# A graph layer on one Trainium2 core: two orders inside the tile loop, the exponential's place on ScalarE and the weighing's on VectorE

## The chip, the cores and the metric

The kernel runs on one core of a Trainium2 chip. Its engines are TensorE (PE; PEld is its weight load), VectorE (DVE), ScalarE (ACT), GpSimd (POOL) and SyncE (SP). Each works through its own instruction queue in the order of the program, and they meet through semaphores: an instruction raises a semaphore when it is done, and another engine's queue waits until the semaphore has a value. The metric is the device time of one execution in microseconds (us). The kernel before takes 1625.65 us, the median of three runs (1624.00, 1625.65 and 1627.71).

## The reference, cut to what matters

There are 3125 nodes with 16 features and 100,000 edges, sorted by their destination node. Of each edge, two 16x16 matrices are computed from its 16 attributes, and both are multiplied by the features of its source node. One of them, `e2`, goes through a softmax over all edges that end in the same node, separately for each of the 256 entries; the other, `e1`, is summed with these weights.

```
w_m = (efeat @ W_msg + b_msg).reshape(E, in_f, -1)
w_a = (efeat @ W_attn + b_attn).reshape(E, in_f, -1)
e1, e2 = w_m * h_src, w_a * h_src
seg_max = segment_max(e2, dst);  ex = exp(e2 - seg_max[dst])
ft = segment_sum(e1 * ex / segment_sum(ex, dst)[dst], dst).sum(axis=1)
out = layernorm(x + ft)
```

## The kernel before, in words

The edges of each node are cut into chunks of at most four (`SLOTS`), and a tile is 256 chunks: 128 partitions times two groups. There are 110 tiles (`TILES`). Everything between the setup (about the first 150 us) and the end (from about 1520 us) is one software pipeline over these tiles. Each engine has its own loop `for t in range(FIRST, LAST + 1)`, with t from -4 to 112, written out by hand; in each pass (an iteration, below) it does different stages of several tiles, in a fixed order.

The stages of a tile, with the lines that the profile names:

- `give_parts` (PE, L825): eight matmuls pick the edge attributes of the tile into `bank_t[0]` and `bank_t[1]`, four for each half. It stands in iteration t for tile t+2, and behind `turn_maxima(t)`.
- `copy_parts` (ACT, L677): two copies, one for each half, from `bank_t` to `partsT`. The first waits for the first four matmuls only.
- `give_features` (PE, L837 and L843), `copy_features` (ACT, L685): the source features. PE waits for the first of the two copies, since it writes into `bank_t[0]` again.
- `products` (PE, L856): the two 16x16 matrices of an edge, four steps j = 0 to 3 over two banks. `times_features` (DVE, L1106) multiplies them into the tile buffer `em`, also in four steps. `em` has four buffers (`RING`), so step 0 of tile t+1 waits until PE has summed tile t-3 (`sums_ready`).
- `max_slots` (DVE, L1131): the maximum of the slots, which needs all four steps of `times_features`; `max_chunks` (DVE, L1139): a second maximum, of what `max_slots` wrote.
- `turn_maxima` (PE, L788): four transposes into `bank_max`. It waits for `max_chunks` of its tile and for `shift` of the tile before, which reads the same bank.
- `run_forward` (DVE, L1116): a scan along the chunks. `turn_back` (PE, L798), `copy_forward` (ACT, L693), `pick_ends` (PE, L808), `copy_maxima` (ACT, L701): the maximum of the whole node comes back to each chunk.
- `shift` (DVE, L1149): `em` minus the maximum, 128x2048 values.
- `exponents` (ACT, L669): the exponential of the shifted half of `em`, 128x2048 values in place. In iteration t it treats tile t-1.
- `weigh` (DVE, L1124): the other half of `em` times the exponential, in two instructions (half 0 and half 1). In iteration t it treats tile t-1 and waits for its exponential.
- `row_places` (ACT, L632 and L636): four short instructions that make the selection matrix for the sums. `end_places` (L645, L649) and `select` (L658, L661) make two others.
- `sum_slots` (PE, L868): the sums over slots and chunks, in fp32, for two groups that take turns in one bank, `bank_sum`. Group 1 waits until ACT has copied group 0 out (`copy_sums`, L710).
- `part1`, `part2`, `part3` (ACT, L596, L608, L616) and `rest1`, `rest2` (DVE, L928, L939): the edge attributes of eight tiles ahead are split into three bf16 parts. This preparation (97 full and one partial block) stops some 20 tiles before the loop ends.

PE's order in an iteration, for the tile numbers see the listing:

```
turn_maxima(t)   give_parts(t + 2)   sum_slots(t - 2, 0, [0])   products(t + 1, 2)
give_features(t + 2)   products(t + 1, 3)   sum_slots(t - 2, 0, [1]), [2]   turn_back(t)
sum_slots(t - 2, 0, [3])   products(t + 2, 0)   pick_ends(t)   sum_slots(t - 2, 1, [0])
products(t + 2, 1)   sum_slots(t - 2, 1, [1, 2, 3])
```

SP's queue issues the loads and stores of the loop and waits for the same semaphores; POOL only gathers the source features (L538).

Of the kernel before, what the change touches and what calls it, by code (L numbers as in the profile page):

```python
# [67 lines left out]
def gnn_kernel(nc, feat_d, src_d, seg_rows_d, seg_last_d, x_d, w_d, b_d, out_d):  # L68
# [10 lines left out]
    with ExitStack() as ctx:  # L79
# [130 lines left out]
        def sums_bank(t, g):  # L210

            return bank_t[1] if t >= TILES - 2 and g == 1 else bank_sum
# [143 lines left out]
        def tile(t):  # L356
            return 0 <= t < TILES
# [7 lines left out]
        def since(eng, s, count):  # L365
            if count > 0:
                eng.wait_ge(s, count)
# [219 lines left out]
        def _(act):  # L587
            act.wait_ge(consts, 1)

            def part1(q):  # L590
                if not prep(q):
                    return
                u, n = q % PREP_RING, prep_rows(q)
                act.wait_ge(in_landed[u], 32 * (q // PREP_RING + 1))
                x = edge_feat[0:n, u, :].rearrange("p (e k) -> p e k", k=FEAT)
                nc.scalar.copy(split_part(q, n, 0, 3), bc(x, 2, [n, PREP_EDGES, 3, FEAT])).then_inc(in_part1, 1)  # L596
# [27 lines left out]
            def row_places(t):  # L624

                if not tile(t):
                    return
                act.wait_ge(chunk_cols, 2)
                since(act, sums_ready, 2 * (t - RING + 1))
                for g in range(GROUPS):  # L630
                    col = GROUPS * t + g
                    nc.scalar.activation(off_row[:, g, :], row_iota[:, :], ACT.Abs,  # L632
                                         bias=t_negrow[:, col:col + 1]).then_inc(row_off, 1)
                for g in range(GROUPS):
                    act.wait_ge(row_off, 2 * t + g + 1)
                    nc.scalar.activation(row_onehot[:, t % RING, g, :], off_row[:, g, :], ACT.Relu,  # L636
                                         bias=one_col[:, 0:1], scale=-1.0).then_inc(onehot_ready, 1)

            def end_places(t):

                if not tile(t):
                    return
                w = t % 2
                act.wait_ge(mask_landed[w], rounds(t, 2))
                nc.scalar.activation(off_diag[:, :], mask[:, w, 2 * WIDE:3 * WIDE], ACT.Abs,  # L645
                                     bias=minus_part[:, 0:1]).then_inc(end_off, 1)
                act.wait_ge(end_off, t + 1)
                since(act, max_back, t - 1)
                nc.scalar.activation(end_onehot[:, w, :], off_diag[:, :], ACT.Relu, bias=one_col[:, 0:1],  # L649
                                     scale=-1.0).then_inc(end_ready, 1)  # L650

            def select(t):

                if not tile(t):
                    return
                w = t % 2
                act.wait_ge(rel_landed[w], rounds(t, 2))
                nc.scalar.activation(off_sel[:, :], rel[:, w, :], ACT.Abs, bias=minus_part[:, 0:1]).then_inc(sel_off, 1)  # L658
                act.wait_ge(sel_off, t + 1)
                since(act, h_ready, t - 1)  # L660
                nc.scalar.activation(sel[:, w, :], off_sel[:, :], ACT.Relu, bias=one_col[:, 0:1],  # L661
                                     scale=-1.0).then_inc(sel_ready, 1)

            def exponents(t):
                if not tile(t):
                    return
                act.wait_ge(shifted, t + 1)
                e = em[:, t % RING, :, :, 0, :]
                nc.scalar.activation(e, e, ACT.Exp).then_inc(exp_done, 1)  # L669

            def copy_parts(t):
                if not tile(t):
                    return
                since(act, prod_ready, 4 * (t - 1))
                for half in range(2):
                    act.wait_ge(t_ready, 2 * t + half + 1)
                    nc.scalar.copy(partsT[0:PROWS, t % 2, half * BOTH:(half + 1) * BOTH],  # L677
                                   bank_t[half][0:PROWS, :]).then_inc(t_copied, 1)

            def copy_features(t):  # L680
                if not tile(t):
                    return
                act.wait_ge(h_ready, t + 1)
                since(act, times_h, 4 * (t - 1))
                nc.scalar.copy(h_rows[:, t % 2, :, :].rearrange("p g k -> p (g k)"),  # L685
                               bank_t[0][:, 0:GROUPS * SLOTS * FEAT]).then_inc(h_copied, 1)

            def copy_forward(t):
                if not tile(t):
                    return  # L690
                act.wait_ge(fwd_back, t + 1)
                since(act, max_back, t)
                nc.scalar.copy(chunk_fwd[:, :], bank_max[:, :]).then_inc(fwd_copied, 1)  # L693

            def copy_maxima(t):
                if not tile(t):
                    return
                act.wait_ge(max_back, t + 1)
                if t >= 2:
                    act.wait_ge(recmax_stored[t % 2], 16 * (t // 2))  # L700
                nc.scalar.copy(node_max[:, t % 2, :], bank_max[:, :]).then_inc(max_copied, 1)  # L701

            def copy_sums(t, g):
                if not tile(t):
                    return
                v = t % OUT_RING
                act.wait_ge(sums_ready, 2 * t + g + 1)
                if t >= OUT_RING:
                    act.wait_ge(rows_stored[v], 16 * (t // OUT_RING))
                nc.scalar.copy(sum_rows[:, v, g, :], sums_bank(t, g)[:, :]).then_inc(sums_copied, 1)  # L710

            for t in range(FIRST, LAST + 1):
                q = t + LEAD
                exponents(t - 1)
                copy_parts(t + 2)
                part1(q)
                copy_features(t + 2)
                copy_forward(t)
                row_places(t)
                copy_sums(t - 2, 0)  # L720
                copy_maxima(t)
                end_places(t + 1)
                select(t + 3)
                part2(q - 1)
                part3(q - 2)
                copy_sums(t - 2, 1)
# [185 lines left out]
        def _(v_eng):  # L912
# [184 lines left out]
            def times_features(t, j):  # L1097
                if not tile(t):
                    return
                v = t % RING  # L1100
                if j == 0:
                    v_eng.wait_ge(h_copied, t + 1)
                    since(v_eng, sums_ready, 2 * (t - RING + 1))
                v_eng.wait_ge(prod_ready, 4 * t + j + 1)
                h = h_rows[:, t % 2, :, FEAT * j:FEAT * (j + 1)]
                V.tensor_tensor(em[:, v, 2 * j:2 * j + 2, :, :, :].rearrange("p s i m o -> p s i (m o)"),  # L1106
                                bank_prod[j % 2][:, :, :].rearrange("p s (i x) -> p s i x", i=FEAT),
                                bc(h, 3, [P, GROUPS, FEAT, 2 * FEAT]), ALU.mult).then_inc(times_h, 1)

            def run_forward(t):  # L1110
                if not tile(t):
                    return
                v_eng.wait_ge(mask_landed[t % 2], rounds(t, 2))
                v_eng.wait_ge(maxT_ready, t + 1)
                since(v_eng, fwd_back, t)
                V.tensor_tensor_scan(fwd_max[:, :], mask[:, t % 2, 0:2 * WIDE], bank_max[:, :], CUT, ALU.add,  # L1116
                                     ALU.max).then_inc(fwd_done, 1)

            def weigh(t, half):
                if not tile(t):  # L1120
                    return
                v_eng.wait_ge(exp_done, t + 1)
                m = em[:, t % RING, 4 * half:4 * half + 4, :, 1, :]
                V.tensor_tensor(m, m, em[:, t % RING, 4 * half:4 * half + 4, :, 0, :], ALU.mult).then_inc(weighted, 1)  # L1124
# [26 lines left out]
            for t in range(FIRST, LAST + 1):  # L1151
                q = t + LEAD
                times_features(t + 1, 0)
                times_features(t + 1, 1)
                run_forward(t)
                times_features(t + 1, 2)
                times_features(t + 1, 3)
                weigh(t - 1, 0)
                max_slots(t + 1)
                weigh(t - 1, 1)  # L1160
                max_chunks(t + 1)
                shift(t)
                rest1(q)
                rest2(q - 1)
# [126 lines left out]
```

## Time and profile before

| | |
|---|---|
| Median of three runs | 1625.65 us |
| Profiled execution, its own time | 1624.55 us |
| Its span, first to last instruction | 1622.8 us |
| DVE busy | 1492.2 us (92% of the span) |
| PE busy | 1305.2 us (80%) |
| ACT busy | 1021.2 us (63%) |
| POOL busy | 971.9 us (60%) |
| Mean granted TensorE clock | 0.976 of full speed |

All rows come from the profiled execution. A row of a timeline gives the start in us, the duration in us, the engine, the line of the kernel and the operation, the tile written and the tiles read, with their shapes, and how many instructions in a row the entry stands for (x2). Behind it, in brackets, stands how long the engine was idle before it and what the profile takes for the releaser; "issue" means that the profile shows nothing that it waited for. An instruction of DVE or ACT often starts before the recorded end of the one in front of it, so the distance between two starts is what an instruction costs its engine, and the duration is a little longer. In this text that distance is called the pitch. Each iteration of the loop shows once in each engine's timeline.

### The profile page before, as it was taken

The page shows a single profiled execution, that of the slowest core. Times are in us where ns is not written, and L with a number is a line of the kernel's source. Part 1 is how long each engine was busy: PE and PEld are TensorE (multiplying, and loading weights), DVE is VectorE, ACT ScalarE, POOL GpSimd, SP SyncE. Part 2 cuts the span into 40 slices and gives each one's busy share as a digit, 9 for nine tenths or more (in the row PEclk, how much of TensorE's full clock was granted, in tenths as well). Part 3 has the DMA queues.
Part 4 walks back from the last instruction along what each step waited for, and adds up shares of the span by engine and source line. Part 5 has one row for each costly group of instructions (what it writes and reads, how often), then busy time and mean ns, then how long its engine had stood idle before and what let it go on. Part 6 is the DMA issues. An engine that isn't in the chain of part 4 may idle for free. (4 is left out here: it accounts for less than half of the span.)

```text
span 1622.8 us, 20981 instructions
## 1 busy us (share of the span) xinstructions
PE 1305.2 (80%) x5657; PEld 673.7 (42%) x5657; DVE 1492.2 (92%) x1519; ACT 1021.2 (63%) x2091; POOL 971.9 (60%) x878
## 2 busy tenths in 40 slices
PE   0004899999999999999999999999999999999930
PEld 0002444444444444444444444444444444444420
DVE  7616999999999999999999999999999999999858
ACT  1003676777677776777677777777677766666445
POOL 5777777777677777776777777777777200000064
PEclk9999899999999999999999999999999999999965
DMA  4314444444444444444444444444444432222152
GB/s 109 89 19 118 106 132 127 122 124 132 122 125 116 124 131 124 122 124 130 123 125 116 130 127 127 118 124 131 124 122 120 119 98 88 82 82 85 53 144 76
DMA packets 175997, 182.89 MB, mean 113 GB/s; under 512 B 48245, under 2 KB 131546, under 8 KB 175881
## 3 DMA queue, kind: packets, MB, share of 16 engines
q1 hardware_dynamic: 142217, 159.14, 31.2%
q0 software_dynamic: 33664, 22.42, 9.7%
q8 instruction: 47, 0.77, 0.2%
q14 instruction: 69, 0.57, 0.1%
HBM read 92.56 MB, written 88.73 MB: 112 GB/s over the span
## 5 line engine op out<-in xcount | busy, mean ns | idle before, releaser
L538 POOL DMA_INDIRECT split<-x_parts,edge_src x784 | 873.9, 1115 | 325.8 <-issue 221.2
L868 PE MATMUL bank_sum<-em,row_onehot 128*128 128x512 f32 x1744 | 853.7, 602 | 28.8 <-ACT sum_rows L710 28.8
L1106 DVE TENSOR_TENSOR em<-bank_prod,h_rows 128x1024 f32<-128x1024 f32 x440 | 515.3, 1212 | 39.6 <-issue 33.1
L868 PEld LDWEIGHTS bank_sum<-em,row_onehot 128*128 128x128 f32 x1744 | 304.1, 189 | 262.4 <-issue 229.7
L1124 DVE TENSOR_TENSOR em<-em 128x1024 f32<-128x1024 f32 x220 | 267.3, 1216 | 3.5 <-ACT em L669 3.5
L856 PE MATMUL bank_prod<-w_rows,partsT 100*128 100x512 bf16 x880 | 267.8, 386 | 1.6 <-DVE em L1106 1.5
L1149 DVE TENSOR_TENSOR em<-em,bank_max 128x2048 f32<-128x2048 f32 x110 | 250.5, 2277 | 2.2 <-ACT node_max L701 2.2
L710 ACT COPY sum_rows<-bank_sum 128x512 f32<-128x512 f32 x218 | 125.7, 576 | 167.1 <-PE bank_sum L868 167.1
L693 ACT COPY chunk_fwd<-bank_max 128x512 f32<-128x512 f32 x110 | 64.5, 586 | 237.2 <-PE bank_max L798 237.2
L669 ACT ACTIVATE em<-em 128x2048 f32<-128x2048 f32 x110 | 210.4, 1913 | 1.8 <-DVE em L1149 1.7
L538 POOL DMA_INDIRECT rec<-sums,rec_from_i x4 | 4.0, 1000 | 277.5 <-DMA sums<-sum_rows 276.6
L856 PEld LDWEIGHTS bank_prod<-w_rows,partsT 100*128 100x128 bf16 x880 | 79.4, 100 | 188.4 <-issue 148.3
L1131 DVE TENSOR_TENSOR max<-em 128x1024 f32<-128x1024 f32 x110 | 133.9, 1218 | 0.1
L1116 DVE TENSOR_TENSOR_SCAN fwd_max<-mask,bank_max 128x512 f32<-128x512 bf16 x110 | 133.0, 1209 | 0.9 <-issue 0.9
L677 ACT CAST partsT<-bank_t 96x512 bf16<-96x512 f32 x220 | 116.0, 579 | 3.9 <-PE bank_t L825 3.9
L808 PE MATMUL bank_max<-chunk_fwd,end_onehot 128*128 128x256 f32 x440 | 114.2, 381 | 0.2 <-ACT chunk_fwd L693 0.2
L808 PEld LDWEIGHTS bank_max<-chunk_fwd,end_onehot 128*128 128x128 f32 x440 | 83.4, 190 | 24.2 <-ACT chunk_fwd L693 2.5
L596 ACT CAST split<-edge_feat 128x384 bf16<-128x384 f32 x98 | 51.0, 521 | 61.5 <-DMA edge_src<-in_src 61.5
L837 PE MATMUL bank_t<-big,flag 8*128 8x128 bf16 x110 | 24.8, 226 | 76.3 <-ACT partsT L677 67.9
L788 PEld LDWEIGHTS bank_max<-ident,chunk_max 128*128 128x128 f32 x440 | 55.1, 142 | 67.8 <-issue 53.1
L798 PEld LDWEIGHTS bank_max<-ident,fwd_max 128*128 128x128 f32 x440 | 55.3, 142 | 58.4 <-issue 57.2
L825 PE MATMUL bank_t<-sel,rec 128*96 128x128 bf16 x880 | 68.9, 222 | 13.0 <-ACT sel L661 13.0
(194 smaller groups left out, 1241.5 us busy)
## 6 DMA issues: line engine op xcount, KB each, us to landing
sums<-sum_rows SPq DMA_DIRECT2D x110, 512.0 KB, 3.0
rec<-split_records SPq DMA_DIRECT2D x220, 144.0 KB, 2.2
split_records<-split SPq DMA_DIRECT2D x97, 288.0 KB
mask<-tile_table SPq DMA_DIRECT2D x110, 192.0 KB, 3.3
split<-x_parts,edge_src POOLq DMA_INDIRECT x784
rel<-tile_table SPq DMA_DIRECT2D x110, 64.0 KB, 2.9
edge_feat<-in_features SPq DMA_DIRECT2D x97, 64.0 KB
flag<-tile_table SPq DMA_DIRECT2D x110, 2.0 KB
```

Source lines behind the costliest of these rows:

```text
L538: return nc.gpsimd.indirect_dma_start(out, None, src, bass.IndirectOffsetOnAxis(idx, 0))
L669: nc.scalar.activation(e, e, ACT.Exp).then_inc(exp_done, 1)
L677: nc.scalar.copy(partsT[0:PROWS, t % 2, half * BOTH:(half + 1) * BOTH], bank_t[half][0:PROWS, :]).then_inc(t_copied, 1)
L710: nc.scalar.copy(sum_rows[:, v, g, :], sums_bank(t, g)[:, :]).then_inc(sums_copied, 1)
L808: mm = nc.tensor.matmul(bank_max[:, g * ATT:(g + 1) * ATT], end_onehot[:, t % 2, g * P:(g + 1) * P], chunk_fwd[:, g * ATT:(g + 1) * ATT], ...
L856: mm = nc.tensor.matmul(bank_prod[j % 2][:, g, :], partsT[:, t % 2, k * P:(k + 1) * P], w_rows[:, :], start=True, stop=True)
L868: mm = nc.tensor.matmul(sums_bank(t, g)[:, :], row_onehot[:, t % RING, g, :], em[:, t % RING, s * GROUPS + g, :, :, :].rearrange("p i m o ...
L1106: V.tensor_tensor(em[:, v, 2 * j:2 * j + 2, :, :, :].rearrange("p s i m o -> p s i (m o)"), bank_prod[j % 2][:, :, :].rearrange("p s (i x) ...
L1116: V.tensor_tensor_scan(fwd_max[:, :], mask[:, t % 2, 0:2 * WIDE], bank_max[:, :], CUT, ALU.add, ALU.max).then_inc(fwd_done, 1)
L1124: V.tensor_tensor(m, m, em[:, t % RING, 4 * half:4 * half + 4, :, 0, :], ALU.mult).then_inc(weighted, 1)
L1131: V.tensor_tensor(max4[:, :, :, :], em[:, v, 0:4, :, 0, :], em[:, v, 4:8, :, 0, :], ALU.max).then_inc(max_half, 1)
L1149: V.tensor_tensor(e, e, bc(m, 1, [P, SLOTS, GROUPS * FEAT, FEAT]), ALU.subtract).then_inc(shifted, 1)
```

## The change

On ScalarE two things move. `copy_parts(t + 2)` goes ahead of `exponents(t - 1)`, and `copy_sums(t - 2, 0)` goes ahead of `row_places(t)`. On VectorE the two `weigh` instructions move up: the first from behind the fourth multiplication to right behind the scan, the second from between the two maxima to between the third and the fourth multiplication. No instruction is added or removed, and no wait is changed.

```diff
             for t in range(FIRST, LAST + 1):
                 q = t + LEAD
+                copy_parts(t + 2)
                 exponents(t - 1)
-                copy_parts(t + 2)
                 part1(q)
                 copy_features(t + 2)
                 copy_forward(t)
+                copy_sums(t - 2, 0)
                 row_places(t)
-                copy_sums(t - 2, 0)
                 copy_maxima(t)
 ...
                 times_features(t + 1, 0)
                 times_features(t + 1, 1)
                 run_forward(t)
+                weigh(t - 1, 0)
                 times_features(t + 1, 2)
+                weigh(t - 1, 1)
                 times_features(t + 1, 3)
-                weigh(t - 1, 0)
                 max_slots(t + 1)
-                weigh(t - 1, 1)
                 max_chunks(t + 1)
                 shift(t)
```

## Rows read from the trace of the kernel before

**Rows 1.** VectorE's timeline, one iteration in the middle of the loop.
```profile
805.27 2.35 DVE L1106 TENSOR_TENSOR em<-bank_prod,h_rows 128x1024 f32<-128x1024 f32 x2 [0.23 <-issue]
807.55 1.21 DVE L1116 TENSOR_TENSOR_SCAN fwd_max<-mask,bank_max 128x512 f32<-128x512 bf16 x1
...
810.92 1.23 DVE L1124 TENSOR_TENSOR em<-em 128x1024 f32<-128x1024 f32 x1
...
814.94 2.27 DVE L1149 TENSOR_TENSOR em<-em,bank_max 128x2048 f32<-128x2048 f32 x1
817.14 0.28 DVE L928 TENSOR_TENSOR in_rest<-edge_feat,split 128x128 f32<-128x128 f32 x1
...
817.84 2.35 DVE L1106 TENSOR_TENSOR em<-bank_prod,h_rows 128x1024 f32<-128x1024 f32 x2 [0.22 <-issue]
```

**Rows 2.** VectorE's timeline, two iterations after the preparation has ended.
```profile
1320.99 2.35 DVE L1106 TENSOR_TENSOR em<-bank_prod,h_rows 128x1024 f32<-128x1024 f32 x2 [0.64 <-issue]
...
1333.56 2.35 DVE L1106 TENSOR_TENSOR em<-bank_prod,h_rows 128x1024 f32<-128x1024 f32 x2 [0.64 <-issue]
```

**Rows 3.** TensorE's waits, 300 to 1300 us: total us, times, longest us.
```profile
PE bank_t L837 <- ACT partsT L677: 51.4, 78, 0.7
PE bank_sum L868 <- ACT sum_rows L710: 19.8, 79, 0.3
```

**Rows 4.** TensorE's timeline, around the same iteration's start.
```profile
802.44 2.74 PE L868 MATMUL bank_sum<-em,row_onehot 128*128 128x512 f32 x6
...
808.14 0.22 PE L837 MATMUL bank_t<-big,flag 8*128 8x128 bf16 x1 [0.66 <-ACT partsT L677]
```

**Rows 5.** ScalarE's timeline, the same iteration.
```profile
805.22 0.59 ACT L710 COPY sum_rows<-bank_sum 128x512 f32<-128x512 f32 x1 [1.39 <-PE bank_sum L868]
805.70 1.91 ACT L669 ACTIVATE em<-em 128x2048 f32<-128x2048 f32 x1
807.51 1.05 ACT L677 CAST partsT<-bank_t 96x512 bf16<-96x512 f32 x2
808.46 0.52 ACT L596 CAST split<-edge_feat 128x384 bf16<-128x384 f32 x1
...
813.43 0.59 ACT L701 COPY node_max<-bank_max 128x512 f32<-128x512 f32 x1
```

**Rows 6.** VectorE's timeline, the first tiles of the loop.
```profile
149.34 1.23 DVE L1106 TENSOR_TENSOR em<-bank_prod,h_rows 128x1024 f32<-128x1024 f32 x1 [6.10 <-PE bank_prod L856]
150.59 1.22 DVE L1131 TENSOR_TENSOR max<-em 128x1024 f32<-128x1024 f32 x1
151.85 0.69 DVE L1139 TENSOR_TENSOR chunk_max<-max 128x512 f32<-128x512 f32 x1
...
172.74 2.27 DVE L1149 TENSOR_TENSOR em<-em,bank_max 128x2048 f32<-128x2048 f32 x1
...
188.73 2.35 DVE L1106 TENSOR_TENSOR em<-bank_prod,h_rows 128x1024 f32<-128x1024 f32 x2 [0.64 <-issue]
```

**Rows 7.** TensorE's timeline, the first tiles of the loop.
```profile
162.91 0.63 PE L788 MATMUL bank_max<-ident,chunk_max 128*128 128x128 f32 x4 [2.90 <-DVE em L1149]
163.38 0.61 PE L825 MATMUL bank_t<-sel,rec 128*96 128x128 bf16 x8
...
175.16 1.09 PE L788 MATMUL bank_max<-ident,chunk_max 128*128 128x128 f32 x4 [3.76 <-DVE em L1149]
176.03 1.06 PE L825 MATMUL bank_t<-sel,rec 128*96 128x128 bf16 x8
```

**Rows 8.** ScalarE's timeline, the last tiles.
```profile
1531.82 1.91 ACT L669 ACTIVATE em<-em 128x2048 f32<-128x2048 f32 x1
```

**Rows 9.** VectorE's timeline, the last tiles.
```profile
1533.76 2.36 DVE L1124 TENSOR_TENSOR em<-em 128x1024 f32<-128x1024 f32 x2 [3.48 <-ACT em L669]
```

**Rows 10.** TensorE's timeline, the last tiles.
```profile
1525.05 1.02 PE L868 MATMUL bank_sum<-em,row_onehot 128*128 128x512 f32 x2
...
1527.62 3.67 PE L868 MATMUL bank_sum<-em,row_onehot 128*128 128x512 f32 x8 [0.60 <-ACT sum_rows L710]
```

## The prediction, made before the changed kernel was run

> **What bounds the kernel now.** I read VectorE's timeline first, because VectorE is the busiest engine, and compared an iteration with preparation to one without. With preparation the iteration takes 817.84 - 805.27 = 12.57 us [rows 1]; without `rest1` and `rest2`, which are some 0.40 us of VectorE work, it takes 1333.56 - 1320.99 = 12.57 us, and the idle time in front of L1106 has grown from 0.23 to 0.64 us [rows 2]. An engine that loses work and doesn't get faster isn't the bound, in spite of its 92%. Over the 42 iterations from 805.27 to 1333.56 the mean is 12.58 us, and this is the number that I compare with.
>
> So I asked what releases L1106 at 805.27. Its first step needs the buffer of `em` that PE has just summed, and PE's last sums end at 802.44 + 2.74 = 805.18 [rows 4]; the profile writes "issue", but this is the release. PE in turn loses time at two places in each iteration: 51.4 / 78 = 0.66 us for `partsT` and 19.8 / 79 = 0.25 us for `sum_rows` [rows 3]. That closes a loop of PE and ACT: PE's sums end (805.18), ACT copies them (805.22), then takes the exponential (805.70), only then copies the parts (807.51) [rows 5], and PE, waiting for the first of the two copies, goes on at 808.14 [rows 4] and works, but for the second wait, until its sums end again. The loop is 12.57 us long. VectorE alone would need less: 0.30 us less with preparation (817.14 plus two pitches of 0.20 is 817.54, and the next iteration starts at 817.84 [rows 1]), that is 12.27, and 0.40 less again without it, 11.87.
>
> **The change, part by part.** ScalarE: with the parts copied ahead of the exponential, PE finds `partsT` ready, and its wait of 0.66 us goes. With the sums of group 0 copied ahead of `row_places`, the wait of 0.25 us goes too. PE gets at least 0.91 us of slack per iteration: its own work is below 12.57 - 0.91 = 11.66 us. The price is a `copy_maxima` some 0.2 us later, since `row_places` is now done nearer to it; it is hidden, because `copy_maxima` ended at 813.43 + 0.59 = 814.02 [rows 5] and `shift`, which waits for it, started at 814.94 [rows 1]. Without that cover of 0.92 us each tenth would go on the path. The loads and stores on SP's queue, and POOL's gathers, have their rings of buffers and move by less than a microsecond; I price them at nothing.
>
> What is late next is the exponential. It used to wait for nothing but ACT's turn; now it stands behind copies that wait for `give_parts`, which on PE stands behind `turn_maxima`, which waits for `shift` of the tile before. At the same time `weigh`, which waits for the exponential, is three instructions earlier on VectorE. Those two moves meet, and a new loop closes through all three engines. Its links, from the start of `shift`:
>
> - `shift` itself: 2.28 us (2.27 in [rows 1]).
> - From its end to PE's transposes: `shift` of 172.74 ends at 175.01, PE starts at 175.16 [rows 6, 7]: 0.15, and at the end of the same view's other case 0.14. I take 0.14.
> - Transposes to `give_parts`: 163.38 - 162.91 = 0.47 us at the clock of 2.4 GHz [rows 7]; 0.87 us at 1.2 GHz (176.03 - 175.16).
> - `give_parts` to the first copy: the first four of eight matmuls. Eight take 0.61 us [rows 7]; by their mean duration of 0.22 the starts lie 0.056 apart, so the fourth ends after 0.39 us, and ACT needs 0.04 more, as it did behind the sums (805.18 to 805.22). 0.43 us. Bounds: 0.39 below, and above the whole eight with release, 0.65. The second copy, half a us later, is never the one that waits.
> - The two copies: 808.46 - 807.51 = 0.95 us [rows 5].
> - The exponential and its release: 1531.82 + 1.91 = 1533.73, and `weigh` starts at 1533.76 [rows 8, 9]: 1.94 us.
>
> Together 6.21 us from the start of `shift` to `weigh`. From there to the next `shift`, on VectorE: in the order before, from the iteration's start to `shift` 814.94 - 805.27 = 9.67 us; the first `weigh` now starts at the place where the scan's successor stood, 807.55 - 805.27 = 2.28 plus a pitch of (810.92 - 807.55) / 3 = 1.12, that is 3.40 us after the iteration's start [rows 1]. Remaining: 6.27 us, if nothing got dearer.
>
> It gets dearer, and this is the second cost. `max_slots` needs the fourth multiplication, and `max_chunks` needs `max_slots`; the `weigh` instructions stood between each of these pairs, and now none does. An instruction with an independent one in front of it has a pitch of 1.12 to 1.14 us against a duration of 1.21 to 1.23: its start overlaps the end of the other. The first tile of the loop, where there is nothing to weigh yet, shows the new neighbours: 150.59 - 149.34 = 1.25 and 151.85 - 150.59 = 1.26 us [rows 6]. Each of the two pairs costs 0.11 to 0.12 us more, 0.23 us together. So 6.50 us. (The Trainium skill, "VectorE: DVE Perf Modes", section "The DRAIN you can't avoid", says that the next operation doesn't start until the pipe is empty in any case, and that a semaphore between two VectorE operations costs nothing extra. The rows disagree: 1.13 against 1.26 us. By the page the 0.23 would be 0, which is rival A.)
>
> The new loop is 6.21 + 6.50 = 12.71 us. VectorE on its own would now need 12.27 + 0.23 = 12.50 with preparation and 12.10 without; PE less than 11.66. The loop through the exponential is the longest: it decides, with and without preparation. Against 12.58 that is 0.13 us more per iteration, and the iterations from tile 3 to tile 107, the last one in which parts are copied, are 104: +13.5 us.
>
> The ends of the loop. At the start, in iteration 1, the exponential is ready 162.77 + 0.14 + 0.47 + 0.43 + 0.95 + 1.94 = 166.70, where `weigh` could start at 163.09 + 3.40 = 166.49; with the 0.23 its `shift`, at 172.74 before [rows 6], comes 0.44 later. In iteration 2 PE runs at 1.2 GHz: transposes 0.40 longer, the parts 0.23 (0.66 for 0.43), so 13.35 us instead of 12.71. The kernel before loses time there too (its iteration 3 starts only at 188.73 [rows 6]); `shift` of tile 3, at 188.73 + 9.67 = 198.4 before, comes at 172.74 + 0.44 + 13.35 + 12.71 = 199.2: +0.85 us. At the end, iteration 108 has no parts to copy, the loop is open, and VectorE's 12.10 hold instead of 12.57: -0.47. In the last iteration the group-0 sums end at 1525.05 + 1.02 = 1526.07; ACT can copy them from 1526.11, needs 0.59 [rows 5], and PE goes on 0.14 later, at 1526.84 instead of 1527.62 [rows 10]: -0.78. All sums behind it move with it.
>
> Sum: 13.5 + 0.85 - 0.47 - 0.78 = +13.1 us. The profiled execution took 1624.55 us, so 1637.7. That execution lay 1.1 us below the median of the runs, well inside their spread of 3.7; I take 1638.
>
> **The rivals.** About 0.2% (3.3 us) is what a measurement of this kernel can tell from no change, which is 0.03 us per iteration.
>
> A, faster: neighbours that depend on each other cost nothing more in the full loop. Place: the two pairs in front of `max_slots` and `max_chunks`; price 0 instead of 0.23. The loop is then 12.48 us, 0.10 below the old one: 104 x -0.10 = -10.4, with the ends some -12: 1613. It decides as soon as the loop is priced 0.13 too high, from whatever link. Against it: both pairs are measured, at 1.25 and 1.26. Chance 7%.
>
> B, no change: the links come out between 12.55 and 12.61, a tenth below my sum; 1625. The old and the new loop lie so near each other that a few links with 0.02 less do it. Chance 8%.
>
> C, faster: the exponential comes in time and VectorE is the bound. 87 iterations with preparation gain 0.08, 17 without it gain 0.48, and the end 0.8: -16, 1609. It needs 0.2 us less in the loop than I find. Chance 3%.
>
> D, much slower: PE's idle time is now in one piece of some 1.2 us in front of the transposes, where before it lay in two pieces, and the granted clock falls. Behind idle times of 2.90 and 3.76 us the transposes ran at 0.63 and at 1.09 us [rows 7]: once at each level. Behind the 0.60 us of [rows 10] nothing slowed. If PE came to the transposes at 1.2 GHz each time, the loop would be 0.64 longer: 104 x 0.77, 1705. Chance 3%.
>
> My own case, the loop between 12.62 and 12.80 us: 79%.
>
> **How the numbers follow.** The predicted time is that of my own case, 1638, whose own range is 1628 to 1647. Slower by over 0.2%: 79 + 3 = 82%. Within: 8%. Faster: 7 + 3 = 10%. The range reaches down over B to 1620, since B is near, and up to 1647, where the upper bound of the `give_parts` link (0.22 x 104 = 23 us more) is taken in for less than half; A, C, D and the rest of that bound stay out, less than 2 in 10.
>
> **What would show it.** In the profile after: the waits of PE for `partsT` and `sum_rows` gone or near nothing, and a wait of about a us for `shift` (L1149) in front of L788 in its place; VectorE idle by some 0.2 us in front of the first L1124 with preparation and 0.6 without, released by ACT L669, and no idle time at L1106; pitches of 1.25 in front of L1131 and L1139; iterations of 12.71 us that are as long with preparation as without. It would be wrong if L1124 never waits (then C), if the pitches in front of the maxima stay 1.13 (A), or if L788 takes 1.1 us (D).

## The result and the profile after

The changed kernel takes 1649.53 us, the median of four runs (1649.21 to 1650.58); the kernel before, beside it, 1625.18 (1624.00 to 1627.71). The ratio is 1.0149, with a 95% interval of 1.0131 to 1.0166: slower by 24.35 us. The forecast was slower by 13, to 1638, with a range up to 1647. So the direction was right, the size was 1.9 times too small, and the time lies outside the range.

VectorE's timeline of the changed kernel, one iteration in the middle; it answers to [rows 1].

```profile
802.39 2.28 DVE L1149 TENSOR_TENSOR em<-em,bank_max 128x2048 f32<-128x2048 f32 x1
804.59 0.28 DVE L928 TENSOR_TENSOR in_rest<-edge_feat,split 128x128 f32<-128x128 f32 x1
804.79 0.28 DVE L939 TENSOR_TENSOR in_rest<-in_rest,split 128x128 f32<-128x128 f32 x1
804.99 2.35 DVE L1106 TENSOR_TENSOR em<-bank_prod,h_rows 128x1024 f32<-128x1024 f32 x2
807.26 1.21 DVE L1116 TENSOR_TENSOR_SCAN fwd_max<-mask,bank_max 128x512 f32<-128x512 bf16 x1
808.67 1.22 DVE L1124 TENSOR_TENSOR em<-em 128x1024 f32<-128x1024 f32 x1 [0.20 <-ACT em L669]
...
812.08 1.22 DVE L1106 TENSOR_TENSOR em<-bank_prod,h_rows 128x1024 f32<-128x1024 f32 x1
813.33 1.22 DVE L1131 TENSOR_TENSOR max<-em 128x1024 f32<-128x1024 f32 x1
814.58 0.69 DVE L1139 TENSOR_TENSOR chunk_max<-max 128x512 f32<-128x512 f32 x1
815.19 2.28 DVE L1149 TENSOR_TENSOR em<-em,bank_max 128x2048 f32<-128x2048 f32 x1
```

The iteration is 815.19 - 802.39 = 12.80 us. The idle time at L1106 is gone, and an idle time of 0.20 stands in front of the first `weigh`, released by the exponential. The two maxima start 1.25 us behind the instruction that they depend on. After the preparation has ended, the iteration is just as long, 1340.26 - 1327.46 = 12.80 us, and the wait has grown to 0.60, as it must when VectorE isn't the bound:

```profile
1327.46 2.28 DVE L1149 TENSOR_TENSOR em<-em,bank_max 128x2048 f32<-128x2048 f32 x1
...
1333.73 1.23 DVE L1124 TENSOR_TENSOR em<-em 128x1024 f32<-128x1024 f32 x1 [0.60 <-ACT em L669]
...
1340.26 2.28 DVE L1149 TENSOR_TENSOR em<-em,bank_max 128x2048 f32<-128x2048 f32 x1
```

The waits in the same stretch, 300 to 1300 us, first VectorE's and then TensorE's; each is the whole answer, where the kernel before had [rows 3].

```profile
DVE em L1124 <- ACT em L669: 15.7, 78, 0.2
```

```profile
PE bank_max L788 <- DVE em L1149: 85.1, 78, 1.1
```

PE no longer waits for `partsT` or `sum_rows`. It waits 1.09 us in one piece for `shift`, in front of the transposes. ScalarE and TensorE in the same iteration; these answer to [rows 5] and [rows 7].

```profile
805.76 1.07 ACT L677 CAST partsT<-bank_t 96x512 bf16<-96x512 f32 x2 [1.41 <-PE bank_t L825]
806.72 1.92 ACT L669 ACTIVATE em<-em 128x2048 f32<-128x2048 f32 x1
```

```profile
804.82 0.63 PE L788 MATMUL bank_max<-ident,chunk_max 128*128 128x128 f32 x4 [1.09 <-DVE em L1149]
805.28 0.61 PE L825 MATMUL bank_t<-sel,rec 128*96 128x128 bf16 x8
```

Every link of the new loop can be read here: `shift` ends at 804.67, the transposes start at 804.82, `give_parts` at 805.28, the copies at 805.76, the exponential at 806.72, and it ends at 808.64, 0.03 before `weigh`.

To see where the 24.6 us between the two spans (1622.8 and 1647.4) arise, I set `shift` of the same tiles side by side. Tiles 3, 107 and 108 of the kernel before:

```profile
198.38 2.28 DVE L1149 TENSOR_TENSOR em<-em,bank_max 128x2048 f32<-128x2048 f32 x1
...
1506.58 2.28 DVE L1149 TENSOR_TENSOR em<-em,bank_max 128x2048 f32<-128x2048 f32 x1
...
1519.15 2.28 DVE L1149 TENSOR_TENSOR em<-em,bank_max 128x2048 f32<-128x2048 f32 x1
```

And tiles 1, 3, 107 and 108 of the changed kernel, with the two waits of the first tiles:

```profile
167.84 1.22 DVE L1124 TENSOR_TENSOR em<-em 128x1024 f32<-128x1024 f32 x1 [0.86 <-ACT em L669]
...
174.37 2.28 DVE L1149 TENSOR_TENSOR em<-em,bank_max 128x2048 f32<-128x2048 f32 x1
...
181.31 1.23 DVE L1124 TENSOR_TENSOR em<-em 128x1024 f32<-128x1024 f32 x1 [0.86 <-ACT em L669]
...
200.65 2.28 DVE L1149 TENSOR_TENSOR em<-em,bank_max 128x2048 f32<-128x2048 f32 x1
...
1532.34 2.28 DVE L1149 TENSOR_TENSOR em<-em,bank_max 128x2048 f32<-128x2048 f32 x1
...
1544.43 2.28 DVE L1149 TENSOR_TENSOR em<-em,bank_max 128x2048 f32<-128x2048 f32 x1
```

| part | forecast | measured |
|---|---|---|
| up to `shift` of tile 3 | +0.85 | 200.65 - 198.38 = +2.27 |
| 104 iterations, tile 3 to 107 | +13.5 (12.71 against 12.58) | (1532.34 - 200.65) - (1506.58 - 198.38) = +23.49 (12.805 against 12.579) |
| iteration 108, loop open | -0.47 | 12.09 - 12.57 = -0.48 |
| the last sums | -0.78 | the last L710 starts at 1570.57, before at 1546.07: +24.50 behind +25.28, so -0.78 |

### The profile page after: what moved, and what is told of

It reads as the page before. It is cut to its first block and busy times, and to the rows that moved or that the text cites. A ratio compares the mean times of both kernels' runs of the same rounds, so it can differ in the third digit from the quotient of the medians.

```text
span 1647.4 us, 20981 instructions
## 1 busy us (share of the span) xinstructions
PE 1306.8 (79%) x5657; PEld 652.9 (40%) x5657; DVE 1513.5 (92%) x1519; ACT 1037.5 (63%) x2091; POOL 950.3 (58%) x878
## 5 line engine op out<-in xcount | busy, mean ns | idle before, releaser
L538 POOL DMA_INDIRECT split<-x_parts,edge_src x784 | 853.5, 1089 | 365.2 <-issue 218.0
L868 PE MATMUL bank_sum<-em,row_onehot 128*128 128x512 f32 x1744 | 843.5, 596 | 0.8 <-ACT sum_rows L710 0.8
L1106 DVE TENSOR_TENSOR em<-bank_prod,h_rows 128x1024 f32<-128x1024 f32 x440 | 525.5, 1215 | 6.3 <-PE bank_prod L856 6.3
L868 PEld LDWEIGHTS bank_sum<-em,row_onehot 128*128 128x128 f32 x1744 | 313.4, 190 | 199.4 <-issue 162.7
L1149 DVE TENSOR_TENSOR em<-em,bank_max 128x2048 f32<-128x2048 f32 x110 | 250.7, 2279 | 2.6 <-ACT node_max L701 2.6
L710 ACT COPY sum_rows<-bank_sum 128x512 f32<-128x512 f32 x218 | 127.8, 586 | 130.8 <-PE bank_sum L868 130.8
L788 PE MATMUL bank_max<-ident,chunk_max 128*128 128x128 f32 x440 | 70.5, 284 | 123.5 <-DVE em L1149 122.5
L856 PEld LDWEIGHTS bank_prod<-w_rows,partsT 100*128 100x128 bf16 x880 | 63.4, 98 | 230.5 <-issue 128.6
L1131 DVE TENSOR_TENSOR max<-em 128x1024 f32<-128x1024 f32 x110 | 134.8, 1225 | 3.7
L788 PEld LDWEIGHTS bank_max<-ident,chunk_max 128*128 128x128 f32 x440 | 46.9, 143 | 211.2 <-issue 209.3
L1139 DVE TENSOR_TENSOR chunk_max<-max 128x512 f32<-128x512 f32 x110 | 76.1, 692 | 3.8
```

The costliest lines, as they stand in the source:

```text
L538: return nc.gpsimd.indirect_dma_start(out, None, src, bass.IndirectOffsetOnAxis(idx, 0))
L788: mm = nc.tensor.transpose(bank_max[:, a * WIDE + g * P:a * WIDE + (g + 1) * P], chunk_max[:, t % 2, g * ATT + a * P:g * ATT + (a + 1) * P ...
L856: mm = nc.tensor.matmul(bank_prod[j % 2][:, g, :], partsT[:, t % 2, k * P:(k + 1) * P], w_rows[:, :], start=True, stop=True)
L868: mm = nc.tensor.matmul(sums_bank(t, g)[:, :], row_onehot[:, t % RING, g, :], em[:, t % RING, s * GROUPS + g, :, :, :].rearrange("p i m o ...
L1131: V.tensor_tensor(max4[:, :, :, :], em[:, v, 0:4, :, 0, :], em[:, v, 4:8, :, 0, :], ALU.max).then_inc(max_half, 1)
L1149: V.tensor_tensor(e, e, bc(m, 1, [P, SLOTS, GROUPS * FEAT, FEAT]), ALU.subtract).then_inc(shifted, 1)
```

## The experiments

The theory: the kernel before is bound by the loop of PE and ACT (12.58 us), the one after by the loop `shift` - transposes - `give_parts` - first copy - exponential - `weigh` - `shift` (12.80 us). The most dangerous rival, R1, came out of the result itself: 12.58 + 0.23 is 12.81. If VectorE had been the bound all along, with its 92% busy time, the two pairs of dependent neighbours alone would explain the whole loss, to the last tenth. The first four kernels each do a part of the change.

**E1, ScalarE's moves alone.** The changed kernel with VectorE's old order:

```diff
-                weigh(t - 1, 0)
                 times_features(t + 1, 2)
-                weigh(t - 1, 1)
                 times_features(t + 1, 3)
+                weigh(t - 1, 0)
                 max_slots(t + 1)
+                weigh(t - 1, 1)
                 max_chunks(t + 1)
```

> Both moves on ScalarE, VectorE's order as before. My theory (the kernel before is bound by the loop of PE and ACT, the one after by a loop shift - transposes - give_parts - first copy - exponential - weigh): the first loop is broken and the second isn't closed, because weigh stands 2.25 us later, so VectorE alone is the bound: 12.27 us per iteration with preparation, 11.87 without, against 12.58. 87 x 0.31 + 17 x 0.71 = 39 us less: 1586 us. Rival R1 (VectorE was the bound all along, and the change only cost the two pairs of dependent neighbours, 12.58 + 0.23 = 12.81 us): VectorE's order is untouched, so no change, 1625 us.

Measured: 1592.47 us (1587.06 to 1596.70) beside 1624.70 of the kernel before; ratio 0.9804, interval 0.9774 to 0.9833. R1 is refuted: with VectorE's order untouched, 32 us go. VectorE's timeline of E1, two iterations with preparation and the last ones without:

```profile
802.55 2.34 DVE L1106 TENSOR_TENSOR em<-bank_prod,h_rows 128x1024 f32<-128x1024 f32 x2
...
814.82 2.34 DVE L1106 TENSOR_TENSOR em<-bank_prod,h_rows 128x1024 f32<-128x1024 f32 x2
...
1285.22 2.34 DVE L1106 TENSOR_TENSOR em<-bank_prod,h_rows 128x1024 f32<-128x1024 f32 x2
...
1297.07 2.34 DVE L1106 TENSOR_TENSOR em<-bank_prod,h_rows 128x1024 f32<-128x1024 f32 x2
```

12.27 and 11.85 us, where 12.27 and 11.87 were forecast, with no idle time at L1106. The median is 6 us above the forecast of 1586, the profiled execution, at 1589.54, 3.5 us. For the latter there is a candidate: now that VectorE has no slack, single late DMAs get through to it. In the waits of E1's TensorE, 300 to 1300 us:

```profile
PE bank_t L837 <- DMA partsT<-tile_table: 4.4, 3, 2.6
```

The three waits lie between 1062 and 1090 us, and VectorE waited 4.3 us in two places right behind them (1.8 at L1106 at 1091 us, 2.5 at L1149 at 1099 us). That late DMAs also make the wider spread of the runs isn't shown; I didn't test it.

**E2, VectorE's moves alone.** The kernel before with the four lines of the change on VectorE.

```diff
                 run_forward(t)
+                weigh(t - 1, 0)
                 times_features(t + 1, 2)
+                weigh(t - 1, 1)
                 times_features(t + 1, 3)
-                weigh(t - 1, 0)
                 max_slots(t + 1)
-                weigh(t - 1, 1)
```

> Only the two weigh instructions moved, ScalarE's order as before. Theory: VectorE alone needs 12.50 us with preparation and 12.10 without, the old loop of PE and ACT still needs 12.58, and the exponential, ahead of the copies, is ready in time: 1625 us, with the pitches of 1.25 in front of L1131 and L1139 hidden in a smaller idle time at L1106. Rival R1: the two pairs cost their 0.23 us in each iteration: 104 x 0.23 = 24 us more, 1649 us, all of the loss.

Measured: 1625.72 us (1624.49 to 1627.45, ten runs) beside 1624.70 (thirteen runs); ratio 1.0005, interval 0.9995 to 1.0015: the same. The pairs are dearer here too (813.24 to 814.49 to 815.75, 1.25 and 1.26 us, in its VectorE timeline), and it costs nothing: the iteration is 12.57 us (803.79 to 816.36 between two `shift`), some 0.07 more than VectorE alone needs. TensorE's waits of E2 are those of the kernel before, almost to the digit of [rows 3]:

```profile
PE bank_t L837 <- ACT partsT L677: 52.6, 80, 0.7
PE bank_sum L868 <- ACT sum_rows L710: 20.0, 80, 0.3
```

One half of the change gains 32 us, the other does nothing, and together they lose 24. The loss is an interaction.

**E3, `copy_parts` alone** (in the kernel before):

```diff
+                copy_parts(t + 2)
                 exponents(t - 1)
-                copy_parts(t + 2)
```

> Only copy_parts moved ahead of the exponential. Theory: PE loses its wait of 0.66 us and keeps the one of 0.25; PE then needs about 11.7 us, VectorE 12.27, so VectorE is the bound and it is as fast as with both moves: 1586 us, 1587 with the last iteration's 0.8 us not gained. Rival R1: 1625 us. Rival R2 (moving the copies ahead delays the exponential and this alone makes a kernel slower, wherever weigh stands): slower than 1625 us.

Measured: 1592.63 us (1591.46 to 1600.07), ratio 0.9815 (0.9790 to 0.9841). The late exponential by itself is harmless; R2 falls. As in E1, the time is some 6 us above the forecast.

**E4, `copy_sums` alone** (in the kernel before):

```diff
+                copy_sums(t - 2, 0)
                 row_places(t)
-                copy_sums(t - 2, 0)
```

> Only copy_sums of group 0 moved ahead of row_places. Theory: PE's wait of 0.25 us and some 0.17 of slack behind it go, the old loop is 12.58 - 0.42 = 12.16 us, below VectorE's 12.27 with preparation and above its 11.87 without: 87 x 0.31 + 17 x 0.42 = 34 us less, 1591 us. Rival R1: 1625 us.

Measured: 1594.48 us (1592.98 to 1596.77), ratio 0.9811 (0.9795 to 0.9828). Without preparation its iteration was to be held by the old loop, at 12.16 us. VectorE's timeline of E4 there:

```profile
1385.01 2.36 DVE L1106 TENSOR_TENSOR em<-bank_prod,h_rows 128x1024 f32<-128x1024 f32 x2 [0.15 <-issue]
...
1397.09 2.35 DVE L1106 TENSOR_TENSOR em<-bank_prod,h_rows 128x1024 f32<-128x1024 f32 x2
```

12.08 us, between VectorE's 11.85 and the forecast. The time is 3.5 us above the forecast of 1591. A slack of 0.3 us per iteration was enough to uncover VectorE, and either of PE's two waits gives it.

**Which of ScalarE's moves closes the new loop.** E9 is the changed kernel without the move of `copy_sums`, E10 the changed kernel without the move of `copy_parts`.

```diff
 (E9, against the changed kernel)
-                copy_sums(t - 2, 0)
                 row_places(t)
+                copy_sums(t - 2, 0)
 (E10, against the changed kernel)
-                copy_parts(t + 2)
                 exponents(t - 1)
+                copy_parts(t + 2)
```

> The changed kernel without the move of copy_sums: the weigh instructions and copy_parts moved. Theory: the new loop (shift, transposes, give_parts, first copy, exponential, weigh) has neither copy_sums nor row_places in it, so it stays 12.80 us, and PE has a wait of 0.25 us back, inside its slack of about 1.1: 1649 us, at most 1 us more for the last iteration. Rival (the two moves on ScalarE add up to the loss): between 1625 and 1649, clearly below 1649.

> The changed kernel without the move of copy_parts: the weigh instructions and copy_sums moved. Theory: the exponential is ahead of the copies again, so the new loop isn't closed; the old loop is 12.16 us; VectorE with its two pairs of dependent neighbours is the bound, 12.50 us with preparation and 12.10 without: 87 x 0.08 + 17 x 0.48 + 0.8 = 16 us less than the kernel before: 1609 us. Rival (weigh right behind the scan is too early in any order of ScalarE): L1124 waits for the exponential and the time is 1625 us or more.

Measured: E9 1651.34 us (1650.87 to 1651.93), ratio 1.0164 (1.0147 to 1.0181), with iterations of 12.80 us; E10 1609.63 us (1608.32 to 1609.79), ratio 0.9907 (0.9890 to 0.9923), with iterations of 12.50 us and no wait of VectorE at all between 300 and 1300 us. E9 is 1.8 us above the changed kernel, where at most 1 was forecast. It is the pair of `copy_parts` and `weigh` that costs; `copy_sums` has no part in the loss.

**E5, the first `weigh` one instruction later** (in the changed kernel):

```diff
-                weigh(t - 1, 0)
                 times_features(t + 1, 2)
+                weigh(t - 1, 0)
                 weigh(t - 1, 1)
                 times_features(t + 1, 3)
```

> The changed kernel, with the first weigh one instruction later: scan, third multiplication, weigh, weigh, fourth multiplication, maxima. Both pairs of dependent neighbours stay. Theory (the loop through the exponential, 12.80 us, of which 6.52 run from the first weigh to shift): that part loses one pitch of 1.13, the loop is 11.67 and no bound any more; VectorE alone needs 12.50 us with preparation, 12.10 without: 87 x 0.30 + 17 x 0.70 = 38 us less than the changed kernel: 1611 us. Rival R1 (VectorE is the bound at 12.80, the order of the others is nothing): as many instructions and pairs as in the changed kernel, so 1649 us.

Measured: 1609.31 us (1608.56 to 1610.40), ratio 0.9906 (0.9890 to 0.9923). Its iteration is 12.49 us (799.51 to 812.00 between two `shift` in its VectorE timeline), and VectorE has no wait between 300 and 1300 us. Moving one instruction by one place is worth 40 us.

**E6, one pair of neighbours less** (in the changed kernel):

```diff
                 times_features(t + 1, 2)
-                weigh(t - 1, 1)
                 times_features(t + 1, 3)
+                weigh(t - 1, 1)
                 max_slots(t + 1)
```

> The changed kernel, with the second weigh between the fourth multiplication and max_slots; the first weigh stays right behind the scan. One of the two pairs of dependent neighbours is gone, and the loop is as long otherwise. Theory: 12.80 - 0.12 = 12.68 us per iteration, 104 x 0.12 = 12.5 us less than the changed kernel: 1637 us, and L1124 still waits for the exponential by 0.20 us or a little more. Rival (the pairs cost nothing in the loop, the whole loss is the late exponential): 1649 us.

Measured: 1635.65 us (1635.08 to 1638.95), 13.9 below the changed kernel, 0.13 us per iteration. VectorE's timeline of E6:

```profile
797.91 2.28 DVE L1149 TENSOR_TENSOR em<-em,bank_max 128x2048 f32<-128x2048 f32 x1
...
804.19 1.23 DVE L1124 TENSOR_TENSOR em<-em 128x1024 f32<-128x1024 f32 x1 [0.20 <-ACT em L669]
...
807.60 1.22 DVE L1124 TENSOR_TENSOR em<-em 128x1024 f32<-128x1024 f32 x1
808.73 1.22 DVE L1131 TENSOR_TENSOR max<-em 128x1024 f32<-128x1024 f32 x1
809.98 0.69 DVE L1139 TENSOR_TENSOR chunk_max<-max 128x512 f32<-128x512 f32 x1
810.59 2.28 DVE L1149 TENSOR_TENSOR em<-em,bank_max 128x2048 f32<-128x2048 f32 x1
```

In front of L1131 the pitch is 1.13 again, in front of L1139 still 1.25, the wait for the exponential is as before, and the iteration is 12.68 us. So the pairs are a part of the loss and have the price of [rows 6]. (The Trainium skill, "VectorE: DVE Perf Modes", section "The DRAIN you can't avoid", reports a chain of copies in which a semaphore after each cost nothing extra; if that held here, E6 would have gained nothing, and the measurement decides against it. The same section also says that a next operation that isn't held starts earlier, which the prediction left out and which agrees with the 1.13.)

**E7, `give_parts` ahead of `turn_maxima` on PE** (in the changed kernel):

```diff
-                turn_maxima(t)
                 give_parts(t + 2)
+                turn_maxima(t)
```

> The changed kernel, with give_parts ahead of turn_maxima in TensorE's order, so that the copies, and behind them the exponential, no longer wait for shift through TensorE. VectorE's and ScalarE's orders are those of the change. Theory: the exponential starts 0.03 us behind shift, at the earliest, instead of some 2 us behind it; weigh never waits, and VectorE alone is the bound: 12.50 and 12.10 us, 1611 us. Rival R4 (the exponential is late because ScalarE has too much ahead of it, not because of TensorE's order): weigh goes on waiting and the time stays within 5 us of 1649.

Measured: 1608.13 us, median of four, three of which lie between 1607.29 and 1608.16 and one at 3565.22, of which there is no trace and whose cause isn't known; ratio of the three 0.9895 (0.9876 to 0.9915). ScalarE's timeline of E7:

```profile
799.91 1.07 ACT L677 CAST partsT<-bank_t 96x512 bf16<-96x512 f32 x2
800.86 1.92 ACT L669 ACTIVATE em<-em 128x2048 f32<-128x2048 f32 x1
```

The copies no longer wait, and the exponential starts 0.52 us behind the end of `shift` (800.34 in VectorE's timeline) instead of 2.05. ScalarE does the same work in the same order as in the changed kernel, so R4 falls: what made the exponential late was PE's order.

**E8, the size of one link.** Both copies wait for all eight matmuls of `give_parts`:

```diff
                 for half in range(2):
-                    act.wait_ge(t_ready, 2 * t + half + 1)
+                    act.wait_ge(t_ready, 2 * t + 2)
```

> The changed kernel, with both copies waiting for all eight matmuls of give_parts. This sizes the link that I had 0.05 us too short: in the changed kernel the first copy starts 0.48 us behind the first of the eight (0.43 forecast). If it is released by the fourth, as I take it, the copy now starts at 0.61 + 0.04 = 0.65, or 0.70 if the true ends lie 0.05 behind the modelled ones: the loop is 0.17 to 0.22 longer, 18 to 23 us: 1667 to 1672 us. Rival (it was released by the last of the eight already): 1649 us.

Measured: 1674.21 us (1672.90 to 1675.58), ratio 1.0308 (1.0290 to 1.0325), 24.7 above the changed kernel, 0.24 per iteration, a little above my upper figure of 1672. The wait of the first `weigh` has grown from 0.20 to 0.43. TensorE's and ScalarE's timelines of E8:

```profile
803.19 0.61 PE L825 MATMUL bank_t<-sel,rec 128*96 128x128 bf16 x8
```

```profile
803.89 1.07 ACT L677 CAST partsT<-bank_t 96x512 bf16<-96x512 f32 x2 [1.64 <-PE bank_t L825]
```

The copy starts 0.70 us behind the first of the eight, 0.09 behind the recorded end of the last; the changed kernel's 0.48 is 0.22 less, four spacings of 0.055. So the fourth releases the first copy, as assumed, but the release comes some 0.05 us later than the recorded ends plus the 0.04 that I had taken from the sums. (The Trainium skill, "Perfetto Trace Analysis", section "Tensor Engine Instruction (MATMUL, LD_WEIGHTS)", says that TensorE's recorded end is computed and not observed, which agrees with a release that doesn't stand at a fixed distance behind it: 0.04 behind the fp32 sums of [rows 4], 0.09 here.) Why the two distances differ no run shows.

All kernels in one table:

| kernel | `copy_parts` ahead | `copy_sums` ahead | `weigh` behind the scan | us |
|---|---|---|---|---|
| before | no | no | no | 1625.18 |
| E2 | no | no | yes | 1625.72 |
| E3 | yes | no | no | 1592.63 |
| E4 | no | yes | no | 1594.48 |
| E1 | yes | yes | no | 1592.47 |
| E9 | yes | no | yes | 1651.34 |
| E10 | no | yes | yes | 1609.63 |
| after | yes | yes | yes | 1649.53 |

E1, E3 and E4 beat both kernels. Their medians lie 2.0 us apart and their runs overlap, so they can't be told from each other.

## Why the prediction was right in kind and wrong in size

**What bounds the kernel before: right.** PE and ACT in a loop, not VectorE. E1, E3 and E4 show it by taking one of PE's waits away, E2 by making VectorE dearer at no cost.

**The waits of PE: right.** Both went. PE's slack, forecast at 0.91 or more in an iteration of 12.57 us, is 1.09 in one of 12.80, in front of L788, as forecast. The price for `copy_maxima` stayed covered.

**The new loop: right in each of its links, and shown.** Cutting it on VectorE (E5, E1), on ScalarE (E10) or on PE (E7) frees the kernel each time.

**The pairs of neighbours: right.** Forecast 0.11 to 0.12 each; E6 measured 0.12 by the iteration and 0.13 by the time.

**What failed: the sum "6.21 + 6.50 = 12.71 us" against 12.58.** The loop is 12.80:

| link | forecast | measured |
|---|---|---|
| `shift` | 2.28 | 2.28 |
| its end to the transposes | 0.14 | 0.15 |
| transposes to `give_parts` | 0.47 | 0.46 |
| `give_parts` to the first copy | 0.43 | 0.48 |
| copies | 0.95 | 0.96 |
| exponential and release | 1.94 | 1.95 |
| `weigh` to `shift` | 6.50 | 6.52 |
| sum | 12.71 | 12.80 |

More than half of the missing 0.09 is the term "the fourth ends after 0.39 us, and ACT needs 0.04 more". The 0.04 came from another group of matmuls, the sums; behind `give_parts` it is 0.09, as E8 shows. The trace of before has no such case at 2.4 GHz in the loop, but it has three at slower matmuls. Two of them take 0.66 us, the value in the prediction's "0.66 for 0.43", and stand ahead of the loop's first transposes; in the third `give_parts` stands right behind `turn_maxima`, as it does in the loop, and the prediction passed it over. TensorE's and ScalarE's timelines:

```profile
139.39 1.06 PE L825 MATMUL bank_t<-sel,rec 128*96 128x128 bf16 x8
...
153.51 1.06 PE L825 MATMUL bank_t<-sel,rec 128*96 128x128 bf16 x8
...
155.57 0.50 PE L843 MATMUL bank_t<-rec,sel 128*128 128x64 bf16 x6
```

```profile
140.05 1.07 ACT L677 CAST partsT<-bank_t 96x512 bf16<-96x512 f32 x2 [0.43 <-PE bank_t L825]
...
154.23 1.07 ACT L677 CAST partsT<-bank_t 96x512 bf16<-96x512 f32 x2 [3.11 <-PE bank_t L825]
...
156.11 0.27 ACT L685 COPY h_rows<-bank_t 128x128 f32<-128x128 f32 x1 [0.40 <-PE bank_t L843]
```

One of these eight matmuls takes 0.314 us, so their starts lie (1.06 - 0.314) / 7 = 0.107 apart and the fourth ends 0.63 after the first start. The copy at 140.05 starts 0.03 behind that end (0.66 in all), the one at 154.23 0.09 behind it (0.72), as in E8. Whether it is the transposes in front that make the difference wasn't tested. With 0.09 for 0.04 the sum would have been 12.76. The rest is four differences of 0.01 to 0.02 in one direction (the transposes' start, the copies, the exponential, `weigh` to `shift`) and one of 0.01 in the other. No link is off by more than 12%, and the loop by 0.7%; but what counts was its difference to the old loop, 0.13 forecast and 0.226 measured, times 104: 10.0 us of the 11.5 that were missing in the span (24.6 against 13.1). Nearly all of the others come from the start.

**The start: partly wrong.** +2.27 instead of +0.85. I forecast a wait of 0.21 us in iteration 1, with PE at 2.4 GHz in its transposes; it was 0.86, as in iteration 2. In the changed kernel the transposes ran slow there too, at a granted clock of 0.50 from 163.30 to 164.40 us. Its TensorE timeline:

```profile
163.33 1.09 PE L788 MATMUL bank_max<-ident,chunk_max 128*128 128x128 f32 x4 [2.73 <-DVE em L1149]
```

In the kernel before the same four took 0.63 [rows 7], at a granted clock of 1.00, and only the next ones 1.09. The idle time in front of them was 2.90 us there and 2.73 here, so its length doesn't tell the two cases apart; why the clock was lower stays open. The 0.86 counts from the recorded end of the scan, the forecast 0.21 from where `weigh` could have started, 0.09 earlier. Counted alike the wait is 0.95, and its excess over the forecast, 0.74, is the largest part of the 1.42. Another 0.41 was there before the loop reached its first `shift`: L1106, at 149.34 before [rows 6], starts at 149.75. I can't say whether the change or the run did that. Most of the rest lies in iterations 2 and 3: 13.47 us for 13.35 (174.37 to 187.84) and 12.81 for 12.71 (187.84 to 200.65).

**The range: too narrow at the top.** I took the upper bound of the `give_parts` link, 0.22 us above my value, "for less than half". A tenth of a microsecond per iteration is 10 us here, and my links were known to some hundredths each. My own case ended at a loop of 12.80 us, and the measured 12.805 alone would have put the time at the edge of the range, 1637.7 + 10.0 = 1647.7; the start put it beyond. Rivals A to D didn't happen: the pitches were 1.25 and not 1.13 (A), the loop was 12.80 and not 12.55 to 12.61 (B), the exponential never came in time in the loop (C), and L788 took 0.63 us there, at a granted clock of 1.00 from 300 to 1300 us (D).

## What to carry to other kernels

An engine that is busy 92% of the time needn't be the bound: look for two stretches in which its load differs and compare the length of an iteration. Two reorderings that are each harmless or good can close a loop together, so whenever a producer is moved later and its consumer earlier, add up the whole round trip, through every engine whose queue order stands in it, and compare it with the iteration. When the forecast is a difference of two nearly equal loops times a hundred iterations, measure each link from start to start, take each release from a row of the very instruction that releases, and let the range carry a hundredth or two per link, all in the same direction.

## What was unexpected of the hardware

A copy on ScalarE released by the bf16 matmuls of `give_parts` starts 0.09 us behind their recorded end (E8, and 154.23 in the kernel before), but 0.03 in the case at 139.39, where no transposes stand in front of them; one released by the fp32 sums 0.04 us behind (805.18 to 805.22 in the kernel before). The type alone doesn't decide it: behind the bf16 matmuls of L843 it is 0.04 too (155.57 + 0.50 = 156.07 to 156.11 in the kernel before). So recorded ends of TensorE aren't good to a few hundredths. And `shift` to transposes, VectorE to TensorE, takes 0.15 us where ScalarE is released by VectorE within 0.03 (162.77 to 162.80 in the kernel before), and VectorE by ScalarE within 0.03 (808.64 to 808.67 in the changed one): a link into PE is the dear one.
